# Attention and routing on one Trainium2 core: one group of batch 1's keys, not two, ahead of batch 0's routing, with minima and the router's rows on ACT

## The chip, the cores and the metric

The kernel runs on one core of a Trainium2 chip. The core has five engines that work beside each other, each through its own list in order: TensorE (PE, matmuls), VectorE (DVE), ScalarE (ACT), GpSimd (POOL) and SyncE (SP), which here only issues DMAs. They wait for each other on semaphores. The metric is the device time of one execution in microseconds (us).

## What is computed

One block of four layers on an input of 2 batches x 2048 rows x 128 columns: attention, a layer of eight experts, a convolution, and the same layer of experts again. Only the first two matter here:

```python
q = elu(q) + 1; k = elu(k) + 1
kv = jnp.einsum('bnhd,bnhm->bhdm', k, v)
k_sum = k.sum(axis=1)
out = jnp.einsum('bnhd,bhdm->bnhm', q, kv)
normalizer = jnp.einsum('bnhd,bhd->bnh', q, k_sum) + EPS
out = out / normalizer[..., None]
x = x + out @ Wproj.T + bproj
...
logits = jnp.clip(xf @ router_w.T, -CLAMP, CLAMP)
top_v, top_i = jax.lax.top_k(logits, 2)
pos = cumsum(onehot(top_i)) - 1
kept = pos < C
buf = buf.at[slot].set(xf[tokens])
```

The attention is linear: `kv` and `k_sum` of a batch need all keys of that batch before any query of it can be answered. The position of a row with its expert counts all rows before it, so the groups are routed in order.

## The kernel before

The 4096 rows lie in SBUF as X, in 8 groups of 512 rows (4 tiles of 128): groups 0 to 3 are batch 0, groups 4 to 7 batch 1. In the code `i` is the batch, `q` the group in it, `g` the group over both, `row(g)` gives (i, q), and `n = other(g)` is the group of batch 1 whose keys are made while group g is routed. Every engine's list is written out by hand as a sequence of calls of small functions; the functions of one step have their part on several engines:

- Keys of a group: DVE takes mean and variance (`key_moments`), POOL the root (`rsqrt`), DVE centres the rows (`key_rows`), PE transposes them (`turn_x`), ACT copies them (`copy_rows`), PE makes queries, keys and values (`keys`), ACT copies v (`copy_v`). phi(x) = elu(x) + 1 is max(x, 0) + exp(min(x, 0)): DVE takes the minima (`negatives`), ACT the exponentials (`exps`), DVE maximum and sum (`phis`). PE then adds k times v in a bank (`add_kv`).
- After a batch's last group DVE copies its sums (`states`). For each group PE multiplies the queries with them (`query`), DVE divides (`normalize`), PE transposes (`turn_att`), ACT copies (`copy_att`), PE projects (`project_att`), DVE adds the result to X (`attend`). POOL adds the projection's bias to X at some time in between (`add_bias`).
- Routing of a group: mean and variance (`route_moments`), root on POOL, centred rows (`route_rows`), transpose on PE (`turn_rows`), transposed copy with scale and shift on ACT (`turned`) and a twin of the rows (`copy_twin`), logits on PE (`router`), the choice of two experts on DVE (`choose`), an exponential of four columns on ACT (`gap_exp`), counts on PE (`count`), weights and slots on DVE (`place`). Then POOL writes row numbers (`number_rows`) and scatters the group's 2 x 512 rows into the experts' slots in DRAM, in 8 indirect DMAs (`scatter`).

Batch 0's keys come first, all four groups. Batch 1's keys are spread over the routing of batch 0: two groups of them are made before group 0 is routed, `other(g)` names the group made beside group g, for g = 0 and 1. Batch 1's `states` thus stand at the end of group 1's part of the loop, and the query of group 4 lies in group 2's part, ahead of its `place`. The loop over `ALL` groups is the same on PE, ACT, DVE and POOL.

When the last scatter has landed, SP loads the first expert's rows and PE begins the experts (`experts(0)`), so that the experts' stage, the convolution, the second routing (interwoven with the convolution, `r = 1`) and the second experts' stage follow. In the second routing the normalised rows are made by ACT already, with a `shift` = -mean x root that POOL multiplies (`scale_shift`). POOL also splits each expert's weights into a high and a low part (`split_weights`); the first two splits are done before the first scatters. The few lines that set the order around the change, on DVE:

```python
for g in ALL:
    n = other(g)
    route_rows(*row(g))
    if g + 1 in ALL:
        attend(*row(g + 1))
    if n:
        key_rows(1, n)
    if g + 1 in ALL:
        route_moments(chain, *row(g + 1), 0)
    choose(chain, *row(g), 0)
...
```

Of the kernel before, what the change touches and what calls it, by code (L numbers as in the profile page):

```python
# [24 lines left out]
def hybrid_block(nc, x, wqkvT, wprojT, bproj, wpe, bpe, stt, wfcT, gammaB, betaB,  # L25
# [42 lines left out]
    with ExitStack() as ctx:  # L68
# [65 lines left out]
        def carve(arena):  # L134
# [82 lines left out]
            "zero_rows", "zero_late", "x_in", "w_att", "w_conv", "consts_pool", "consts", "chain", "rooted",  # L217
# [75 lines left out]
        def other(g):  # L293

            return g + 2 if g + 2 < GPB else None
# [35 lines left out]
        def _(eng):  # L331
# [9 lines left out]
            eng.dma_start(X[:, 0:rt, :], x_v[:, 0:rt, :]).then_inc(s["x_in"], 16)  # L341
# [3 lines left out]
            for b in range(1, B):  # L345

                eng.wait_ge(s["x_in"], 16 * b)
                eng.dma_start(X[:, b * rt:(b + 1) * rt, :], x_v[:, b * rt:(b + 1) * rt, :])\
                   .then_inc(s["x_in"], 16)
# [98 lines left out]
        def _(eng):  # L448
# [145 lines left out]
            add_bias(0, GPB - 1)  # L594
            rsqrt("a", grp(1, 1))
            rsqrt("r", grp(0, 0, 0))
            rsqrt("a", grp(1, 2))
            for b in range(2):
                split_weights(0, b, 0)
            for g in ALL:  # L600
                if g + 1 in ALL:
                    rsqrt("r", grp(*row(g + 1), 0))
                if g + 3 < GPB:
                    rsqrt("a", grp(1, g + 3))
                if g < GPB:
                    add_bias(1, g)
                number_rows(*row(g), 0)
                scatter(*row(g), 0)
# [63 lines left out]
        def _(eng):  # L672
# [16 lines left out]
            def exps(i, q):  # L689
                eng.wait_ge(s["q_negs"], grp(i, q))  # L690
                eng.wait_ge(s["q_done"], grp(i, q) - 1)
                eng.activation(q_exp[:, :], q_neg[:, :], ACT.Exp).then_inc(s["q_exps"], 1)
                eng.wait_ge(s["k_negs"], grp(i, q))
                eng.wait_ge(s["k_done"], grp(i, q) - 1)
                eng.activation(k_exp[:, :], k_neg[:, :], ACT.Exp).then_inc(s["k_exps"], 1)
# [63 lines left out]
            copy_rows(1, 1)  # L759
            copy_v(1, 1)  # L760
            exps(1, 1)
# [42 lines left out]
            def normed(norm, to, tile_at, ready):  # L804
# [831 lines left out]
```

## Time and profile before

| what | value |
|---|---|
| three runs, median (lowest to highest) | 1050.64 us (1049.66 to 1051.97) |
| the profiled execution | 1051.09 us |
| its span, first to last instruction | 1049.2 us |
| mean granted clock of TensorE, share of full speed | 0.826 |
| busy in the span: PE, DVE, ACT, POOL | 795.2, 638.9, 303.2, 685.7 us |
| busy from 78 to 104 us, of 26 us: PE, DVE, ACT, POOL | 18.63, 19.68, 7.84, 15.87 us |
| busy from 130 to 156 us, of 26 us: PE, DVE, ACT, POOL | 16.73, 18.81, 4.20, 19.59 us |

All times within the execution count from the span's start. The keys of batch 0 take the first 39 us; the first routing's scatters run from 82 to 184 us; the first experts' stage begins at 190 us. A row of a timeline gives the start, the duration, the engine, the line of the kernel, the operation, output<-input, their sizes, how many instructions of the kind are merged in the row, and in brackets how long the engine was idle before, and what ended that. The tile called arena holds the many tiles of attention one after the other, so names there are told apart by the line.

### The profile page before, as it was taken

The numbers are of one execution on the slowest core, as the hardware profiler recorded it, in microseconds if no ns is written. First come the engines' busy times: TensorE is split into PE (matmuls) and PEld (weight loads), VectorE is DVE, ScalarE is ACT, GpSimd is POOL, SyncE is SP. The second block draws the span as 40 slices with busy tenths as digits, with TensorE's granted clock in tenths as the row PEclk, the third lists the DMA queues.
The fourth block names the chain that finished last, engine by engine and source line by source line (L and its number), as shares of the span: only waits on it lengthen the run. The fifth ranks groups of instructions, "written<-read, shape, count | busy, mean of one in ns | idle before, by whom it ended". The sixth has DMA issues, their size and how long they took to land. (4 is left out here: it accounts for less than half of the span.)

```text
span 1049.2 us, 15702 instructions
## 1 busy us (share of the span) xinstructions
PE 795.2 (76%) x5264; PEld 624.2 (59%) x5264; DVE 638.9 (61%) x1543; ACT 303.2 (29%) x592; POOL 685.7 (65%) x539
## 2 busy tenths in 40 slices
PE   4777651699999994589766768777863299999993
PEld 3656441699999991244332424253431299999993
DVE  5677777366554542598877879786864145455541
ACT  2222110344443431222131313121121144444340
POOL 5246777278877763376687768767544557788774
PEclk9877555799999996688888697777766599999997
DMA  9994121244544436745270716262502225554434
GB/s 187 209 194 131 59 66 46 59 80 83 85 81 82 84 31 131 94 52 84 37 106 24 105 32 93 54 72 62 69 25 91 72 27 105 95 95 84 81 31 101
DMA packets 102257, 86.55 MB, mean 82 GB/s; under 512 B 8304, under 2 KB 85744, under 8 KB 102128
## 3 DMA queue, kind: packets, MB, share of 16 engines
q1 hardware_dynamic: 75056, 66.70, 32.9%
q0 software_dynamic: 27136, 19.02, 13.4%
q8 instruction: 36, 0.59, 0.3%
q14 instruction: 29, 0.24, 0.1%
HBM read 48.41 MB, written 39.39 MB: 84 GB/s over the span
## 5 line engine op out<-in xcount | busy, mean ns | idle before, releaser
L555 POOL DMA_INDIRECT resid<-yb,send_at x160 | 252.1, 1576 | 92.3 <-DVE yb L1070 50.5
L1385 PE MATMUL bank<-xbT_hi,w_lo 128*128 128x256 f32 x640 | 195.7, 306 | 5.3 <-DVE xbT_lo L1051 4.9
L1387 PE MATMUL bank<-xbT_hi,w_hi 128*128 128x256 f32 x640 | 182.2, 285 | 0.0
L1386 PE MATMUL bank<-xbT_lo,w_hi 128*128 128x256 f32 x640 | 182.2, 285 | 0.0
L1060 DVE TENSOR_TENSOR hid<-silu_g,bank 128x512 f32<-128x512 f32 x160 | 109.9, 687 | 94.0 <-PE bank L1387 66.5
L1188 DVE TENSOR_TENSOR arena_w<-taps,arena 128x2048 f32<-128x2048 f32 x64 | 153.5, 2402 | 16.4 <-PE bank L1527 10.5
L1410 PE MATMUL bank<-w_sb,hid 128*128 128x128 f32 x1280 | 155.6, 275 | 0.0
L1410 PEld LDWEIGHTS bank<-w_sb,hid 128*128 128x128 f32 x1280 | 149.8, 192 | 0.0
L731 ACT ACTIVATE silu_g<-bank 128x512 f32<-128x512 f32 x160 | 94.2, 589 | 178.3 <-PE bank L1387 178.1
L517 POOL DMA_INDIRECT slots<-xf,scatter_at x64 | 85.7, 1338 | 70.9 <-DVE scatter_at L1043 47.8
L1385 PEld LDWEIGHTS bank<-xbT_hi,w_lo 128*128 128x128 f32 x640 | 123.3, 193 | 7.9 <-DVE xbT_lo L1051 6.5
L1386 PEld LDWEIGHTS bank<-xbT_lo,w_hi 128*128 128x128 f32 x640 | 124.0, 194 | 0.0
L1387 PEld LDWEIGHTS bank<-xbT_hi,w_hi 128*128 128x128 f32 x640 | 123.4, 193 | 0.0
L1527 PE MATMUL bank<-arena_w,pick 128*32 128x512 f32 x512 | 83.7, 732 | 13.3 <-DVE arena_w L1188 13.2
L1051 DVE TENSOR_TENSOR xbT_lo<-xbT,xbT_hi 128x256 fp32r<-128x256 f32 x80 | 54.4, 680 | 64.2 <-ACT xbT_hi L726 56.7
L517 POOL DMA_INDIRECT slots<-xf_twin,scatter_at x64 | 69.5, 1085 | 19.7 <-issue 19.7
L624 POOL TENSOR_TENSOR arena<-arena,stt_sb 128x512 f32<-128x512 f32 x32 | 65.5, 2045 | 23.6 <-DVE arena L1171 21.3
L1489 PE MATMUL bank<-gate_w,ci 128*128 128x512 f32 x64 | 46.5, 816 | 41.8 <-DVE arena L1171 33.1
L1070 DVE TENSOR_TENSOR yb<-bank,xb 128x256 f32<-128x256 f32 x80 | 33.8, 423 | 62.6 <-PE bank L1410 62.3
L723 ACT ACTIVATE xbT<-bank,betaF_sb,gammaF_sb 128x256 f32<-128x256 f32 x80 | 45.2, 565 | 68.3 <-PE bank L1379 68.3
L1379 PE MATMUL bank<-ident,xb 128*128 128x128 f32 x160 | 31.6, 280 | 39.0 <-DMA xb<-slots 39.0
L631 POOL TENSOR_TENSOR arena<-arena,e_max 128x512 f32<-128x512 f32 x32 | 54.9, 1725 | 3.9 <-PE bank L1499 3.9
(171 smaller groups left out, 1222.5 us busy)
## 6 DMA issues: line engine op xcount, KB each, us to landing
taps<-ci_pad SPq DMA_DIRECT2D x56, 268.0 KB, 9.5
slots<-arena_w SPq DMA_DIRECT2D x16, 650.0 KB, 14.0
xb<-slots SPq DMA_DIRECT2D x16, 650.0 KB, 6.7
w_sb<-w12T SPq DMA_DIRECT2D x16, 512.0 KB, 3.9
w_sb<-w3T SPq DMA_DIRECT2D x16, 256.0 KB, 4.4
resid<-X SPq DMA_DIRECT2D x16, 256.0 KB, 2.3
resid<-yb,send_at POOLq DMA_INDIRECT x160, 3.3
taps<-ci_pad SPq DMA_DIRECT2D x8, 267.5 KB, 15.4
```

What stands on the lines that cost most here:

```text
L517: eng.indirect_dma_start(slots[r], bass.IndirectOffsetOnAxis(scatter_at[p][:, n:n + 1], 0), (xf, xf_twin)[n % TOPK][p][:, n // TOPK, :], None,
L555: eng.indirect_dma_start(resid[r], bass.IndirectOffsetOnAxis(send_at[b][:, t:t + 1], 0), yb[b][:, t, :], None, compute_op=ALU.add).then_in ...
L624: eng.tensor_tensor(energy[j % 2][:, :, :], gated[j % 2][:, :, :], stt_sb[:, :, :], ALU.add).then_inc(s["energy_ready"], 1)
L631: eng.tensor_tensor(e_sub[j % 2][:, :, :], energy[j % 2][:, :, :], over(e_max[j % 2][:, :], 1, KP), ALU.subtract).then_inc(s["sub_ready"], 1)
L731: eng.activation(silu_g[f][:, :, :], bank[2 + f][:, :].rearrange("p (a n) -> p a n", a=2), ACT.Silu).then_inc(s["silu_ready"], 1)
L1060: eng.tensor_tensor(hid[n % 2][:, 2 * f:2 * f + 2, :], silu_g[f][:, :, :], bank[4 + f][:, :].rearrange("p (a n) -> p a n", a=2), ALU.mult)\
L1188: eng.tensor_tensor(prod[odd][:, :, :], taps[p][:, odd:D:2, 8 * g:8 * g + GN], over(eT[p][:, g, :], 1, 4), ALU.mult).then_inc(s["prod_read ...
L1385: eng.matmul(to, ws[1], xs[0], start=True, stop=False)
L1386: eng.matmul(to, ws[0], xs[1], start=False, stop=False)
L1387: return eng.matmul(to, ws[0], xs[0], start=False, stop=True)
L1410: mm = eng.matmul(bank[6 + q][:, C * t:C * (t + 1)], hid[q][:, a, P * t:P * (t + 1)], w3_sb[b][:, a, :], start=(a == 0), stop=(a == FT - 1))
L1527: mm = eng.matmul(bank[5][32 * n:32 * (n + 1), :], pick[:, o % 2, :], prod[o % 2][:, n, :], start=(o == 0), stop=(o == 7))
```

## The change

Batch 1's keys: one group of them, not two, is made before group 0 is routed; `other(g)` is now g + 1, so groups 1 to 3 of batch 1 are made beside the routing of groups 0 to 2. The lists of PE, ACT, DVE and POOL are rearranged around it: the query of group 1 and its division stand behind group 0's attention and its router statistics; within the loop PE makes a group's keys ahead of the next query; ACT runs the small exponential behind the keys' exponentials; at the border of the batches (`last_keys`, and `g + 1 == GPB`) the query of group 4 comes behind group 2's `place` and batch 1's `states`, and group 4's attention is added behind group 3's `choose`. Each minimum becomes a Relu of the negated bank on ACT, followed by an exponential of its negative. The router's normalised rows of the first routing are made by ACT with root and shift, as in the second, with two new waits for the shared root tile. A bias of batch 1 comes behind the scatters of its loop turn, a split of expert weights before and one after the first router root. X's first four tiles are loaded by a DMA of their own.

```diff
 def other(g):
-            return g + 2 if g + 2 < GPB else None
+            return g + 1 if g + 1 < GPB else None
...
-            eng.dma_start(X[:, 0:rt, :], x_v[:, 0:rt, :]).then_inc(s["x_in"], 16)
+            eng.dma_start(X[:, 0:GT, :], x_v[:, 0:GT, :]).then_inc(s["x_in"], 16)
+            eng.dma_start(X[:, GT:rt, :], x_v[:, GT:rt, :]).then_inc(s["x_rest"], 16)
...
+                if norm == "r":
+                    eng.wait_ge(s["xf_ready"], grp(i, q, r) - 1)
...
+            split_weights(0, 0, 0)
             rsqrt("a", grp(1, 1))
-            rsqrt("r", grp(0, 0, 0))
-            rsqrt("a", grp(1, 2))
-            for b in range(2):
-                split_weights(0, b, 0)
+            scale_shift("r", 0)
+            split_weights(0, 1, 0)
             for g in ALL:
                 if g + 1 in ALL:
-                    rsqrt("r", grp(*row(g + 1), 0))
-                if g + 3 < GPB:
-                    rsqrt("a", grp(1, g + 3))
+                    scale_shift("r", g + 1)
+                if g + 2 < GPB:
+                    rsqrt("a", grp(1, g + 2))
+                number_rows(*row(g), 0)
+                scatter(*row(g), 0)
                 if g < GPB:
                     add_bias(1, g)
-                number_rows(*row(g), 0)
-                scatter(*row(g), 0)
...
+                    eng.activation(neg[:, :], bk[:, :], ACT.Relu, scale=-1.0).then_inc(s[negs], 1)
+                    eng.wait_ge(s[negs], grp(i, q))
+                    eng.wait_ge(s[done], grp(i, q) - 1)
+                    eng.activation(exp[:, :], neg[:, :], ACT.Exp, scale=-1.0).then_inc(s[exps], 1)
...
             for g in ALL:
                 n = other(g)
+                route_rows(*row(g), 0)
+                if n:
+                    copy_rows(1, n)
                 turned(*row(g), 0)
                 copy_twin(*row(g), 0)
                 if n:
-                    copy_rows(1, n)
                     copy_v(1, n)
+                    exps(1, n)
                 gap_exp(*row(g), 0)
-                if n:
-                    exps(1, n)
                 if g + 2 in ALL:
                     copy_att(*row(g + 2))
...
+                eng.wait_ge(s["rstd_r"], grp(i, q, r) - 1)
                 moments(chain, "r", lambda j: tile_of(X, i, q, j), 1.0 + LN_EPS, LN_EPS * LN_EPS)
...
                 choose(chain, *row(g), 0)
-                if n:
-                    if n + 1 < GPB:
-                        key_moments(chain, 1, n + 1)
-                    negatives(1, n)
-                if g + 2 in ALL:
+                if g + 1 == GPB:
+                    attend(*row(g + 1))
+                    route_moments(chain, *row(g + 1), 0)
+                if n and n + 1 < GPB:
+                    key_moments(chain, 1, n + 1)
+                if g + 2 in ALL and not last_keys:
                     normalize(chain, *row(g + 2))
                 place(chain, *row(g), 0)
                 if n:
                     phis(1, n)
-                if n == GPB - 1:
+                if last_keys:
                     states(1)
+                    normalize(chain, *row(g + 2))
```

How instructions now stand on two engines is best seen in their lists. First PE, at the border of the batches, before: from the router's transpose of group 2 to the logits of group 3 (L1348 transposes router rows, L1355 is the router, L1322 the query, L1364 to L1368 the counts, L1331 the attention's transpose, L1340 the projection).

```order
L1348 MATMUL bank<-ident,xf 128x128 x4
L1355 MATMUL bank<-router_sb,xfT 128x8 x4
L1322 MATMUL bank<-arena 128x144 x4
L1364 MATMUL bank<-hits,before 128x32
...
L1368 MATMUL bank<-hits_before,ones 128x32
L1331 MATMUL bank<-ident,arena 128x128 x4
L1340 MATMUL bank<-wproj_sb,arena 128x128 x4
L1348 MATMUL bank<-ident,xf 128x128 x4
L1355 MATMUL bank<-router_sb,xfT 128x8 x4
```

And the same stretch of the changed kernel (L1334 router rows, L1341 router, L1279 and L1285 queries, keys and values, L1294 k times v, L1350 to L1354 counts, L1308 query, L1317 transpose, L1326 projection).

```order
L1334 MATMUL bank<-ident,xf 128x128 x4
L1341 MATMUL bank<-router_sb,xfT 128x8 x4
L1279 MATMUL bank<-arena,wqkv_sb 128x512
L1285 MATMUL bank<-wqkv_sb,arena 128x128 x8
L1294 MATMUL bank<-arena 128x129 x4
L1350 MATMUL bank<-hits,before 128x32
...
L1354 MATMUL bank<-hits_before,ones 128x32
L1294 MATMUL bank<-arena 128x129 x4
L1308 MATMUL bank<-arena 128x144 x4
L1317 MATMUL bank<-ident,arena 128x128 x4
L1326 MATMUL bank<-wproj_sb,arena 128x128 x4
L1334 MATMUL bank<-ident,xf 128x128 x4
```

The keys of batch 1's last group and the last k times v now stand between group 2's router and group 4's query, and the query has moved behind the counts, with its transpose and projection still ahead of group 3's router rows.

Second ACT, one turn of the loop that also makes keys, before (L707 the transposed copy, L764 the twin, L681 the copy of centred rows, L686 the copy of v, L713 the small exponential, L692 and L695 the keys' exponentials, L700 the attention's copy).

```order
L707 ACTIVATE xfT<-bank,betaF_sb,gammaF_sb 128x512
L764 ACTIVATE xf_twin<-xf 128x4x128
L681 ACTIVATE arena<-bank 128x512
L686 ACTIVATE arena<-bank 128x4x128
L713 ACTIVATE e_gap<-gap 128x4
L692 ACTIVATE arena<-arena 128x512
L695 ACTIVATE arena<-arena 128x512
L700 ACTIVATE arena<-bank 128x512
```

And the changed kernel (L768 the router's normalised rows, L698 and L701 Relu and exponential).

```order
L768 ACTIVATE xf<-X,shift_r,rstd_r 128x128 x4
L683 ACTIVATE arena<-bank 128x512
L713 ACTIVATE xfT<-bank,betaF_sb,gammaF_sb 128x512
L781 ACTIVATE xf_twin<-xf 128x4x128
L688 ACTIVATE arena<-bank 128x4x128
L698 ACTIVATE arena<-bank 128x512
L701 ACTIVATE arena<-arena 128x512
L698 ACTIVATE arena<-bank 128x512
L701 ACTIVATE arena<-arena 128x512
L719 ACTIVATE e_gap<-gap 128x4
L706 ACTIVATE arena<-bank 128x512
```

The small exponential has moved behind the four activations of the keys, and the normalised rows are the first of the turn.

## Rows read from the trace of the kernel before

**Rows 1.** The core's span: us, mean granted clock of TensorE.

```profile
core 0: 1049.2 us, clock 0.826
```

**Rows 2.** Timeline of POOL: first router root, bias, first scatters of groups, last scatter.

```profile
57.57 1.01 POOL L486 TENSOR_TENSOR rstd_r<-var_eps_r,minus_half 128x4 f32<-128x4 f32 x1 [11.23 <-DVE var_eps_r L910]
...
82.21 1.20 POOL L517 DMA_INDIRECT slots<-xf,scatter_at  x1 [3.44 <-issue]
...
93.41 1.26 POOL L586 TENSOR_TENSOR X<-X,bproj_sb 128x512 f32<-128x512 f32 x1
...
112.58 1.16 POOL L517 DMA_INDIRECT slots<-xf,scatter_at  x1 [1.74 <-DVE scatter_at L1043]
...
126.11 1.04 POOL L517 DMA_INDIRECT slots<-xf,scatter_at  x1 [0.90 <-POOL xf_twin L528]
...
183.16 0.97 POOL L517 DMA_INDIRECT slots<-xf_twin,scatter_at  x1 [0.30 <-issue]
```

**Rows 3.** Timeline of PE: the first matmul of the experts.

```profile
190.06 0.69 PE L1379 MATMUL bank<-ident,xb 128*128 128x128 f32 x2 [20.51 <-DMA xb<-slots]
```

**Rows 4.** Timeline of POOL: first root of all; a shift in the second routing.

```profile
9.80 1.05 POOL L486 TENSOR_TENSOR rstd_a<-var_eps_a,minus_half 128x4 f32<-128x4 f32 x1 [0.21 <-DVE var_eps_a L910]
...
484.68 0.20 POOL L497 TENSOR_TENSOR shift_r<-neg_mean_r,rstd_r 128x4 f32<-128x4 f32 x1
```

**Rows 5.** Timeline of DVE: pieces of keys, attention and routing.

```profile
17.47 0.69 DVE L934 TENSOR_SCALAR arena<-bank 128x512 f32<-128x512 f32 x1 [0.83 <-PE bank L1293]
...
65.57 2.14 DVE L915 TENSOR_SCALAR xf<-X,mv_r,rstd_r 128x128 f32<-128x128 f32 x4
...
79.47 0.16 DVE L1025 TENSOR_SCALAR den<-e_gap 128x4 f32<-128x4 f32 x1
...
81.09 0.69 DVE L943 SCALAR_TENSOR_TENSOR arena<-bank,arena 128x512 f32<-128x512 f32 x1
...
84.04 1.12 DVE L915 TENSOR_SCALAR arena<-X,mv_a,rstd_a 128x128 f32<-128x128 f32 x4
...
101.24 0.69 DVE L980 TENSOR_TENSOR X<-bank,X 128x512 f32<-128x512 f32 x1
...
104.02 0.19 DVE L1001 TENSOR_SCALAR logits<-bank 128x32 f32<-128x32 f32 x1 [0.50 <-PE bank L1355]
...
106.75 0.29 DVE L965 TENSOR_SCALAR arena<-bank 128x32 f32<-128x32 f32 x2
...
108.46 0.16 DVE L1025 TENSOR_SCALAR den<-e_gap 128x4 f32<-128x4 f32 x1
```

**Rows 6.** Timeline of ACT: copy of v, transposed copy, normalised rows (second routing).

```profile
23.90 0.60 ACT L686 ACTIVATE arena<-bank 128x512 f32<-128x512 f32 x1 [1.96 <-PE bank L1299]
...
102.08 0.78 ACT L707 ACTIVATE xfT<-bank,betaF_sb,gammaF_sb 128x512 f32<-128x512 f32 x1 [4.93 <-PE bank L1348]
...
486.08 1.64 ACT L806 ACTIVATE xf<-X,shift_r,rstd_r 128x128 f32<-128x128 f32 x4
```

**Rows 7.** Timeline of PE: keys, k times v, query, projection, router rows, router.

```profile
73.95 1.92 PE L1293 MATMUL bank<-arena,wqkv_sb 128*128 128x512 f32 x2
75.65 2.36 PE L1299 MATMUL bank<-wqkv_sb,arena 128*128 128x128 f32 x16
...
98.67 1.16 PE L1308 MATMUL bank<-arena 128*128 128x129 f32 x8 [2.16 <-DVE arena L947]
...
103.83 2.27 PE L1322 MATMUL bank<-arena 128*128 128x144 f32 x8
...
110.40 2.08 PE L1340 MATMUL bank<-wproj_sb,arena 128*128 128x128 f32 x8 [0.69 <-ACT arena L700]
...
112.88 1.12 PE L1348 MATMUL bank<-ident,xf 128*128 128x128 f32 x4 [0.40 <-DVE xf L915]
...
127.88 1.88 PE L1355 MATMUL bank<-router_sb,xfT 128*128 128x8 f32 x8 [0.87 <-ACT xfT L707]
```

**Rows 8.** Stretch of 26 us: busy time by engine, granted clock, DMA share, GB/s.

```profile
104.00:130.00 26.00, 15.61 (x76) 12.65 (x77) 19.73 (x103) 4.20 (x8) 19.39 (x23) 0.57 0.19 58
```

More of the change, by code:

```diff
@@ L216, in hybrid_block @@
         s = {n: sem(n) for n in (
-            "zero_rows", "zero_late", "x_in", "w_att", "w_conv", "consts_pool", "consts", "chain", "rooted",
+            "zero_rows", "zero_late", "x_in", "x_rest", "w_att", "w_conv", "consts_pool", "consts", "chain", "rooted",
             "var_a", "rstd_a", "xn_ready", "xnT_ready", "xnT_copied", "q_ready", "k_ready", "v_ready",
@@ L758, in _, with normed, route_rows @@
             copy_att(0, 1)
-            copy_rows(1, 1)
-            copy_v(1, 1)
-            exps(1, 1)
+            def normed(norm, to, tile_at, ready):
+                for j in range(GT):
+                    ins = eng.activation(to[:, j, 0:C], tile_at(j), ACT.Identity, scale=rstd[norm][:, j:j + 1],
+                                         bias=shift[norm][:, j:j + 1])
+                ins.then_inc(s[ready], 1)
+            def route_rows(i, q, r):
+                eng.wait_ge(s["rstd_r"], grp(i, q, r))
+                if rows_moved(i, q - 2, r):
+                    eng.wait_ge(scattered[q % 2], rows_moved(i, q - 2, r))
+                eng.wait_ge(s["xfT_ready"], grp(i, q, r) - 2)
+                normed("r", xf[q % 2], lambda j: tile_of(X, i, q, j), "xf_ready")
             def copy_twin(i, q, r):
@@ L802, in copy_inverse @@
                 eng.activation(z_inv[:, :], bank[7][:, :], ACT.Copy).then_inc(s["inv_copied"], 1)
-            def normed(norm, to, tile_at, ready):
-                for j in range(GT):
-                    ins = eng.activation(to[:, j, 0:C], tile_at(j), ACT.Identity, scale=rstd[norm][:, j:j + 1],
-                                         bias=shift[norm][:, j:j + 1])
-                ins.then_inc(s[ready], 1)
             def z_rows(i, q):
@@ L835, in _ @@
                 if late:
-                    route_rows(*row(g - 1))
+                    route_rows(*row(g - 1), 1)
                 if next_:
@@ L1117, in _ @@
             key_moments(chain, 1, 1)
-            negatives(1, 0)
+            attend(0, 0)
+            route_moments(chain, 0, 0, 0)
             normalize(chain, 0, 1)
-            attend(0, 0)
             phis(1, 0)
-            key_rows(1, 1)
-            route_moments(chain, 0, 0, 0)
-            key_moments(chain, 1, 2)
-            negatives(1, 1)
-            phis(1, 1)
             for g in ALL:
                 n = other(g)
-                route_rows(*row(g))
-                if g + 1 in ALL:
+                last_keys = n == GPB - 1
+                if g + 1 in ALL and g + 1 != GPB:
                     attend(*row(g + 1))
@@ L1464, in _ @@
                     add_kv(1, n - 1)
+                if g + 2 in ALL and not last_keys:
+                    query(*row(g + 2))
                 count(*row(g), 0)
+                if last_keys:
+                    add_kv(1, n)
+                    query(*row(g + 2))
                 if g + 2 in ALL:
                     turn_att(*row(g + 2))
-                if n == GPB - 1:
-                    add_kv(1, n)
             experts(0)
```

49 lines of the change are left out of this document (13 added, 36 removed).

## The prediction

> **What bounds the kernel now.** I read the span of the core first [rows 1], then the timeline of POOL over the first routing [rows 2], because the experts of the first stage cannot begin before its last scatter: TensorE's first expert matmul stood idle for 20.51 us until the gathered rows came back from memory [rows 3]. So what counts is when that last scatter ends, 183.16 + 0.97 = 184.1 us; all later stages are unchanged and move with it. Call S0 to S7 the start of the first scatter of each group of 512 rows. S0 is 82.2, S2 112.6, S3 126.1 [rows 2]. From S3 on POOL stands still for nothing but its own queue, 0.90 us before S3, and takes 184.1 - 126.1 = 58.0 us to the end. Between S2 and S3 it takes 13.5 us for eight scatters, one root, one bias and two iotas: POOL's own pace where a bias is in the cycle. Before S0, POOL is largely idle (11.23 us before the first root of the router's norm [rows 2]) and the path runs over DVE, ACT and PE. So there are two questions: how much earlier S0 becomes, and whether rows then arrive at POOL's pace.
>
> **Loading the first tiles apart: nothing.** DVE could take the first statistics sooner, but POOL had been idle for only 0.21 us when it took the first root [rows 4], and that root also waits for the six weight loads, now behind one issue more on SP's queue. At stake are 0.2 us down, and I allow 0.5 up; I take 0.
>
> **Minima on ACT, in the keys of batch 0: later by 1.5 us.** Removed from DVE are 16 instructions of 0.69 us [rows 5], which ran while it would have waited anyway. They come back on ACT at 0.60 for a copy of 512 columns out of a bank [rows 6], behind the copy of v, and each exponential waits for the one just before it. A group's two phis thus end two activations later, 1.2 us, plus what each costs in waiting for its own engine; part is hidden, since the next group's matmuls do not need them. Ends: 0 if all is hidden, 2.5 if it adds up over the groups; I take 1.5, nearer to one group's 1.2.
>
> The Trainium skill, "ScalarE: Activation LUTs", section "Rules for kernel authors", speaks against this edit: minima and the like belong on VectorE, per element up to about three times faster there (in bf16). Here the rows have fp32 out of a bank, 0.60 on ACT against 0.69 on DVE, so the trace does not bear it out; what three times would do is a rival below.
>
> **One group before the routing: S0 earlier.** Ahead of batch 0's first router statistics DVE no longer does the second attention division (1.71, from 106.75 to 108.46), two phis (1.2, from 79.47 + 1.62 on, two of 0.69 overlapping) and a centering (1.12) [rows 5]: 4.0 less, minus the 1.5 above, makes the root 2.5 us earlier. The normalised rows began 65.57 - 57.57 = 8.0 us after that root began [rows 2, 5], since statistics, minima and phis of group 1 stood between on DVE. On ACT they wait for the copy of the second attention transpose instead (division 1.71, transpose 1.12, copy 0.60): 3.3 us after the root, 4.7 sooner; and four activations take 1.64 against 2.14 [rows 5, 6], 0.5 sooner. Ready 7.7 us earlier, then. From there to S0 it was 82.2 - 67.7 = 14.5 us. Now: 2.25 until PE may transpose group 1's centred rows, which it has in front (projection 2.08, attention added 0.69 and centering 1.12, less the 1.64 beside them); transposes 1.12 + 1.12; transposed copy 0.78; router 1.88; queries, keys and values 4.1 (73.95 to 78.0); copy of v 0.60; four activations 2.4, because the routing's small exponential is now queued behind them; placing, 79.47 to the scatter at 82.21, 2.74 [rows 2, 5, 6, 7]: 17.0, or 2.5 more. **S0 = 82.2 - 7.7 + 2.5 = 77.0.** The two splits of expert weights, moved between the roots, fall into POOL's idle time; if the weights had not landed by then, the first router root would wait behind them.
>
> **S0 to S2: paced by the chain, not POOL.** The order listing shows ACT's small exponential behind four activations, three times. From one placing to the next, in order: placing 1.62, phis 1.2, attention added 0.69, centering 1.12, two transposes 2.24, transposed copy 0.78, router 1.88, queries to values 4.1, copy 0.60, four activations 2.4 [rows 5, 6, 7], and ten handovers of 0.05 (idle 0.87 around a copy of 0.78 leaves 0.09 for two [rows 6, 7]): 17.1 us. POOL alone would need 13.5 + 0.2 for the new multiplication [rows 2, 4], and once a further root. So S1 = 94.1 and S2 = 111.2, still 1.4 before the old one.
>
> **S2 to S3: the border of the batches.** This term decides. Before, batch 1's keys were complete one group earlier, so the border's query and division lay beside other work. Now they come after the placing of group 2, and PE's order puts batch 1's first projection ahead of turning group 3's rows. From that placing's end, 1.1 before S2 (81.09 to 82.21), all in a row: phis 1.2; k times v 1.16; query 2.27; division 1.71; transpose 1.12; copy 0.60; projection 2.08; transpose of the router's rows 1.12; copy 0.78; router 1.88; choosing 2.73 (104.02 to 106.75); attention added and statistics 2.3 (101.24 to 103.5); division 1.71; placing to scatter 2.74 [rows 2, 5, 6, 7]. That is 23.4; less 1.1, plus 0.7 for handovers: 23.0, against POOL's 13.7. **S3 = 134.2,** 8.1 later than before.
>
> TensorE's share in that is at 1.2 GHz, as in the stretch from 104 to 130 us, granted 0.57 [rows 8], full speed being 2.4. At 2.4 its 8.5 us of 1.2 GHz rows would lose half, 4.2. I take the slower level since this chain leaves PE idle between pieces, as there.
>
> **S3 to the end, and the sum.** 58.0, plus batch 1's last bias, moved behind S3, 1.26, plus 0.2 for each of three multiplications [rows 2, 4]: 59.9. The normalised rows take 1.64 on ACT against 1.12 on DVE, but begin at the same wait for the scatter two groups before, so POOL stays the pace. End: 134.2 + 59.9 = 194.1 against 184.1, **10.0 us later**. The profiled execution took 1051.1 us (span 1049.2 [rows 1]) and would take 1061.1; it lay 0.45 above the median of three runs, so the forecast is 1050.6 + 10.0 = 1060.6. The second routing gets two new waits (statistics for the last root, the root for the last rows); both are met an iteration earlier: 0.
>
> **The rivals.**
> 1. *POOL never waits* (faster): the early start is kept if the border's chain fits in POOL's cycle. 77.0 + 14.9 + 13.7 + 13.7 + 59.9 = 179.2, 4.9 earlier: 1045.7. For it: POOL waited 0.90 us or less from S3 on. Against it: 23.0 must lose 9.3, and the faster clock gives only 4.2. Chance 0.08.
> 2. *TensorE at 2.4 GHz throughout*: S0 sooner by half the projection, 76.0; cycles of 14.9 and 13.9 (the transposes, router and part of the keys at half); border 18.8: 76.0 + 14.9 + 13.9 + 18.8 + 59.9 = 183.5, 0.6 earlier: 1050.0, no change. Against it: 0.57 granted. Chance 0.10.
> 3. *ACT becomes the bound*: were a minimum there to take three times DVE's 0.69, about 2.1, each group's pair would add 3.0; for the last key group, S0 and two cycles 12: 1072.6. The page named above would have it so in the extreme; 0.60 speaks against. Chance 0.04.
>
> **How the numbers follow.** My forecast has the remaining 0.78. A difference of 0.2%, 2.1 us, is about what a measurement of this kernel can tell. Faster: rival 1 and a little of rival 2, 0.10; within: the rest of it and the forecast's near edge, 0.09; slower: 0.81. Low end 1052: half the gain of the faster clock (2.1 at the border, 3 in the cycles) and the keys hidden (1.5), with S0 another 2 earlier. High end 1066: keys 1.0 later, each cycle 1.5 longer by slower matmuls, border 1.5 longer.
>
> **What would show it.** Right: first scatter near 77, an idle of some 9 us on POOL ahead of the fourth group's scatters, ended by DVE, and PE's query, projection and router in a row behind one another there; last scatter's end near 194. Wrong: POOL without waits over 2 us between groups 2 and 3 (then rival 1), a granted clock near 1.0 from 77 to 134 us (rival 2), or activations out of a bank well above 0.60 (rival 3).

## The result, and the profile after

The changed kernel takes 1065.68 us (median of 4 runs, 1063.91 to 1067.76) against 1051.04 for the kernel before in the same comparison: ratio 1.0141, 95% interval 1.0118 to 1.0164. It is 14.6 us slower; 10.0 were forecast, and 1065.68 lies just inside the range of 1052 to 1066; two of the four runs lie above it. The profiled execution is the one of 1067.76.

The core's span after (us, mean granted clock of TensorE), which answers to [rows 1]:

```profile
core 0: 1066.0 us, clock 0.822
```

POOL's timeline after (start and duration in us, engine, line, operation, output<-inputs; in brackets the idle time before it and what ended that), which answers to [rows 2]: the first scatters of groups 0 to 3 with the first router root and the root at the border of the batches.

```profile
57.15 1.01 POOL L496 TENSOR_TENSOR rstd_r<-var_eps_r,minus_half 128x4 f32<-128x4 f32 x1 [6.32 <-DVE var_eps_r L915]
...
79.94 1.20 POOL L520 DMA_INDIRECT slots<-xf,scatter_at  x1 [5.10 <-issue]
...
98.87 1.04 POOL L520 DMA_INDIRECT slots<-xf,scatter_at  x1 [4.50 <-DVE scatter_at L1033]
...
115.77 1.04 POOL L520 DMA_INDIRECT slots<-xf,scatter_at  x1 [4.13 <-DVE scatter_at L1033]
...
135.48 1.04 POOL L496 TENSOR_TENSOR rstd_r<-var_eps_r,minus_half 128x4 f32<-128x4 f32 x1 [8.43 <-DVE var_eps_r L915]
...
139.53 1.04 POOL L520 DMA_INDIRECT slots<-xf,scatter_at  x1 [2.52 <-DVE scatter_at L1033]
...
198.28 0.97 POOL L520 DMA_INDIRECT slots<-xf_twin,scatter_at  x1 [0.30 <-issue]
```

Read it by the gaps. S0 to S3 are the starts of the first scatters of groups 0 to 3, and a cycle is the time from one of them to the next. Before, POOL waited 0.90 us ahead of S3 and 1.74 ahead of S2 [rows 2], and 3.33 ahead of S1:

```profile
98.23 1.04 POOL L517 DMA_INDIRECT slots<-xf,scatter_at  x1 [3.33 <-DVE scatter_at L1043]
```

Now it waits 8.43 for the statistics and 2.52 for the places ahead of S3, both from DVE, and 4.50 and 4.13 ahead of S1 and S2. Against the forecast (us):

| | before | forecast | after |
|---|---|---|---|
| S0 | 82.21 | 77.0 | 79.94 |
| S0 to S1 | 16.02 | 17.1 | 18.93 |
| S1 to S2 | 14.35 | 17.1 | 16.90 |
| S2 to S3 (border) | 13.53 | 23.0 | 23.76 |
| S3 to last scatter's end | 58.02 | 59.9 | 59.72 |
| last scatter's end | 184.13 | 194.1 | 199.25 |
| from there to the span's end | 865.1 | 865.1 | 866.8 |

Thus 15.1 of the 16.8 us by which the span grew lie in the first routing. The first expert matmul still waits for gathered rows, 19.98 us against 20.51 [rows 3], so the experts did move with the last scatter.

The border on PE after, which answers to [rows 7]: k times v, query, transpose, projection, router rows, router, one behind the other.

```profile
116.21 2.09 PE L1294 MATMUL bank<-arena 128*128 128x129 f32 x8 [5.09 <-DVE arena L945]
118.83 2.29 PE L1308 MATMUL bank<-arena 128*128 128x144 f32 x8 [0.53 <-DVE arena L955]
...
123.00 1.11 PE L1317 MATMUL bank<-ident,arena 128*128 128x128 f32 x4 [1.89 <-DVE arena L969]
...
124.80 2.07 PE L1326 MATMUL bank<-wproj_sb,arena 128*128 128x128 f32 x8 [0.69 <-ACT arena L706]
126.67 1.06 PE L1334 MATMUL bank<-ident,xf 128*128 128x128 f32 x4
128.60 1.88 PE L1341 MATMUL bank<-router_sb,xfT 128*128 128x8 f32 x8 [0.87 <-ACT xfT L713]
```

TensorE's granted clock over the first two cycles, the border and the rest of the routing (stretch, length, busy PE, granted clock, DMA share, GB/s). From the border on it is 0.50, the lower of the two levels, as [rows 8] suggested:

```profile
79.94:98.87 18.93, 13.48 (x70) 0.66 0.14 42
98.87:115.77 16.90, 9.27 (x49) 0.72 0.16 49
115.77:139.53 23.76, 14.42 (x59) 0.50 0.11 33
139.53:199.25 59.72, 25.08 (x116) 0.50 0.18 58
```

The start, on DVE after: batch 0's states, and the centering of batch 1's first group, which takes 3.28 us, against 1.12 in [rows 5].

```profile
40.74 0.28 DVE L952 TENSOR_TENSOR arena<-bank,same_head 128x128 f32<-128x128 f32 x1
...
44.98 3.28 DVE L920 TENSOR_SCALAR arena<-X,mv_a,rstd_a 128x128 f32<-128x128 f32 x4
```

And POOL beside it, where the first split of expert weights now stands:

```profile
44.21 1.04 POOL L580 CAST w_hi<-w_sb 128x1024 fp32r<-128x1024 f32 x1 [1.04 <-DMA w_sb<-w3T]
45.33 2.34 POOL L582 TENSOR_TENSOR w_lo<-w_sb,w_hi 128x1024 fp32r<-128x1024 f32 x1
```

### The profile page after: what moved, and what is told of

It is laid out like the page before. It is cut to its first block and busy times, and to the rows that moved or that the text cites. A ratio compares the mean times of both kernels' runs of the same rounds, so it can differ in the third digit from the quotient of the medians.

```text
span 1066.0 us, 15738 instructions
## 1 busy us (share of the span) xinstructions
PE 796.7 (75%) x5264; PEld 625.2 (59%) x5264; DVE 622.6 (58%) x1495; ACT 325.5 (31%) x640; POOL 685.8 (64%) x547
```

## The experiments

All kernels below start from the changed kernel unless the text says otherwise. A ratio is to the kernel before, 95% interval behind it. "Last scatter" is the end of the last scatter of the first routing: 184.13 before, 199.25 after.

### 1. The border

Edit of the first run: in batch 0's last turn (group 3) PE turns and routes group 3's rows first; batch 1's last k times v goes between the two, and its first query, transpose and projection, which stood ahead of them, come behind. DVE's division and ACT's copy move along.

```
+                border = g + 1 == GPB
-                if g + 1 in ALL:
+                if g + 1 in ALL and not border:
                     project_att(*row(g + 1))
...
                 turn_rows(*row(g), 0)
+                if border:
+                    add_kv(1, g)
                 router(*row(g), 0)
...
+                if border:
+                    query(*row(g + 1))
...
+                if border:
+                    turn_att(*row(g + 1))
+                    project_att(*row(g + 1))
```

> Edit: the changed kernel, but group 3 is routed beside the border of the batches, not behind it: PE turns group 3's rows and makes its logits ahead of group 4's query and projection, ACT makes its rows ahead of copying group 4's attention, DVE chooses and places group 3 before it adds group 4's attention. Theory A (the border chain on DVE, PE and ACT decides): from the first scatter of group 2 to that of group 3 it was 23.8 us, now 16 to 17, POOL waiting some 3 us for group 4's variance in place of 8.4 + 2.5; the last scatter ends near 192 instead of 199.25, the total is 7 us less than the changed kernel's. Rival B (POOL's own list or the scatters' landing set the pace there): 23 to 24 us as before, total within 1 us.

Measured: 1058.34 us, ratio 1.0073 (1.0048 to 1.0098). The border takes 17.25 us, 6.5 less; the second cycle takes 1.4 more, the first 1.7 less, at a granted clock of 0.70 in place of 0.66. The last scatter ends at 192.19, 7.1 sooner. POOL at the border, which now waits 3.54 and 0.90 us:

```profile
130.09 1.04 POOL L496 TENSOR_TENSOR rstd_r<-var_eps_r,minus_half 128x4 f32<-128x4 f32 x1 [3.54 <-DVE var_eps_r L917]
...
132.52 1.03 POOL L520 DMA_INDIRECT slots<-xf,scatter_at  x1 [0.90 <-POOL xf_twin L531]
```

What follows: half of the loss is the order at the border, not the lead itself. Another order with the same lead gives 7 us of it back.

Second run: the lead of two groups comes back (and before's order of the lists), all else of the change stays.

```
-            return g + 1 if g + 1 < GPB else None
+            return g + 2 if g + 2 < GPB else None
```

> Edit: two groups of batch 1's keys ahead of the routing again, with the lists in the order of the kernel before; minima and router rows stay on ACT, first tiles apart, bias behind the scatters. Theory A (the lead is what costs): S2 to S3 falls back to 13.7 to 15 us, the first scatter comes at 82 to 85, the last ends at 186 to 188, total 2 to 4 us over the kernel before. Rival C (minima and router rows on ACT, or the bias behind the scatters, are what costs): the last scatter still ends past 194, total over 1060.

Measured: 1051.82 us, ratio 1.0010 (0.9992 to 1.0028), the same as before. S0 is 83.79, S2 to S3 13.69, and the last scatter ends at 185.21, sooner than theory A had it. The lead, the border it makes and the lists written for it (the small exponential's place on ACT among them) cost 14.0 of the 15.1 us; the other parts together cost 1.1 in the order of the kernel before. It does not follow that each of them costs nothing, as the next runs show.

### 2. The split of expert weights

Edit: the first split goes behind the first router root instead of ahead of it.

```
-            split_weights(0, 0, 0)
             rsqrt("a", grp(1, 1))
             scale_shift("r", 0)
-            split_weights(0, 1, 0)
+            split_weights(0, 0, 0)
```

and the second into the first turn of the loop.

> Edit: the changed kernel with the two splits of expert weights behind the first and second router root on POOL. In the changed kernel the first split ran from 44.2 to 47.7 and DVE's centering of four tiles beside it took 3.28 us instead of 1.1. Theory D (POOL's split slows DVE, and all behind it moves): the centering takes 1.1 to 1.3, the first scatter comes 2 us sooner (77.9), the total is 2 us under the changed kernel. Rival (the border sets the end whatever comes before): first scatter 2 sooner, total unchanged.

Measured: 1064.64 us, ratio 1.0126 (1.0097 to 1.0155). S0 is 76.92, 3.0 sooner, and the last scatter ends at 196.29, also 3.0 sooner. DVE's centering, and POOL's split:

```profile
44.23 1.11 DVE L921 TENSOR_SCALAR arena<-X,mv_a,rstd_a 128x128 f32<-128x128 f32 x4
```

```profile
55.39 1.03 POOL L580 CAST w_hi<-w_sb 128x1024 fp32r<-128x1024 f32 x1
```

The centering is back at 1.11 us. In the traces with the split in its early place the centering took 2.55 to 3.99 us, by how much of the split lay beside it: 2.55 where it began at 44.98 and the split ended at 46.69, 3.99 where it began at 42.42 and the split ran from 42.84 to 46.33. In four more with the split behind the root it took 1.10 or 1.11. PE could turn the centered rows only after all four pieces. From batch 0's states to the attention added it went 40.74 to 54.77 in the changed kernel and 39.70 to 51.80 here, 1.93 us faster; the other 1.0 is that the states themselves came sooner, in the same code. The medians show 1.0 of the 3.0, and their intervals overlap, so they do not tell theory D from its rival; the scatters of the trace do. The remaining 2 are within what later stages vary by (below).

### 3. The minima and the small exponential

Edit: the minima go back to DVE, ahead of the exponentials on ACT.

```
+                eng.tensor_scalar(q_neg[:, :], at_q[:, :], 0.0, None, ALU.min).then_inc(s["q_negs"], 1)
...
-                    eng.activation(neg[:, :], bk[:, :], ACT.Relu, scale=-1.0).then_inc(s[negs], 1)
```

> Edit: the changed kernel with the minima back on DVE, two exponentials per group on ACT, all else kept. Theory A: the keys of batch 0 end 2.2 us sooner, the third cycle (where the small exponential was last, 5.7 us of wait on DVE) gains 1.2, the cycles before it nothing since the division was last there: total 3 to 4 us under the changed kernel. Rival C (ACT is the bound): all cycles fall by 2 or more and the total by 8 or more.

Measured: 1059.13 us, ratio 1.0069 (1.0046 to 1.0092). The last scatter ends at 194.75, 4.5 sooner: 0.35 at S0, 1.96 and 1.46 in the two cycles, 0.69 at the border. Theory A foresaw the second cycle but gave the first nothing (the next run shows where its gain lies), and the median, 6.6 under the changed kernel's, fell by more than its 3 to 4. The states came 2.7 sooner, at 38.04, but S0 gained little of it. The centering, now earlier, met the split in full, and PE's matmuls of keys and values took 3.01 us, against 1.95 in the changed kernel, ahead of the projection for which the attention's sum then waited 1.30 us more:

```profile
42.42 3.99 DVE L916 TENSOR_SCALAR arena<-X,mv_a,rstd_a 128x128 f32<-128x128 f32 x4
...
50.14 3.01 PE L1294 MATMUL bank<-wqkv_sb,arena 128*128 128x128 f32 x16
...
54.08 0.69 DVE L983 TENSOR_TENSOR X<-bank,X 128x512 f32<-128x512 f32 x1 [1.30 <-PE bank L1335]
```

Edit of the next run: on ACT the small exponential goes ahead of the four activations, nothing else.

```
                     copy_v(1, n)
-                    exps(1, n)
                 gap_exp(*row(g), 0)
+                if n:
+                    exps(1, n)
```

> Edit: in the changed kernel ACT issues the small exponential of the routing (from gap to e_gap) ahead of the next keys' four activations, not behind them; nothing else. Theory A (read from the trace of the changed kernel: in the first two cycles DVE's placing starts right behind the division, which ended last; only in the third did it wait, 5.71 us, for e_gap): S0, S1-S0 and the border stay within 0.5 us, S2-S1 falls from 16.9 to about 15, the last scatter of the first routing ends about 2 us sooner (197), median near 1063.5. Rival B (the forecast's count: the four activations, 4 x 0.6 us, lie in every cycle): S1-S0 and S2-S1 each fall by about 2.4 and the last scatter ends 5 us sooner (194), median near 1061. Rival C (what releases ACT's exponentials only swaps places): no cycle changes by over 0.5.

Measured: 1062.05 us, ratio 1.0091 (1.0069 to 1.0113). S0 is 80.57, the cycles take 16.94 and 14.46, the border 22.73, and the last scatter ends at 194.42. Both cycles fell, by 2.0 and 2.4, and the sum, 4.8 sooner, is B's; but in the first cycle B's cause is not there, and A had given that cycle nothing. In the changed kernel the placing of the third group (the one that S2 belongs to) stood 5.71 us for the exponential:

```profile
94.63 0.29 DVE L963 TENSOR_SCALAR arena<-bank 128x32 f32<-128x32 f32 x2 [1.60 <-PE bank L1308]
...
113.24 0.17 DVE L1015 TENSOR_SCALAR den<-e_gap 128x4 f32<-128x4 f32 x1 [5.71 <-ACT e_gap L719]
```

and here 3.00, so that S1 to S2 fell by 2.4 as A has it:

```profile
93.29 0.29 DVE L964 TENSOR_SCALAR arena<-bank 128x32 f32<-128x32 f32 x2 [1.12 <-PE bank L1309]
...
109.44 0.17 DVE L1016 TENSOR_SCALAR den<-e_gap 128x4 f32<-128x4 f32 x1 [3.00 <-ACT e_gap L719]
```

In the first cycle the division waited for PE's query in both kernels (1.60 and 1.12), and the placing followed it without a wait, so the small exponential was not what ended last there. The 2.0 us by which that cycle fell lie in PE's rows, whose stretch was granted 0.80 in place of 0.66. In the changed kernel the projection, the first transposes and the keys and values took

```profile
78.69 1.72 PE L1326 MATMUL bank<-wproj_sb,arena 128*128 128x128 f32 x8 [0.69 <-ACT arena L706]
82.53 1.11 PE L1272 MATMUL bank<-ident,arena 128*128 128x128 f32 x4 [2.12 <-DVE arena L920]
...
88.95 3.62 PE L1285 MATMUL bank<-wqkv_sb,arena 128*128 128x128 f32 x16
```

and here

```profile
79.33 1.16 PE L1327 MATMUL bank<-wproj_sb,arena 128*128 128x128 f32 x8 [0.69 <-ACT arena L706]
82.55 0.66 PE L1273 MATMUL bank<-ident,arena 128*128 128x128 f32 x4 [2.06 <-DVE arena L921]
...
88.14 3.24 PE L1286 MATMUL bank<-wqkv_sb,arena 128*128 128x128 f32 x16
```

With the router's transposes (1.06 to 0.60) and k times v (1.26 to 1.06) that is 2.05 us. The border's 1.0 lies in k times v likewise, 1.16 us for 2.09. In the run with the minima on DVE these matmuls took the same times as here to 0.02 us, so its 1.96 in the first cycle and its 0.69 at the border lie there too. Six traces with one group of lead line up so: 0.66 with 18.93 and 18.92 us, 0.70 with 17.21, 0.80 with 16.94, 16.96 and 16.97. What decides between these clocks wasn't isolated.

Third run: the kernel before, with only the minima moved to ACT.

```
-                negatives(0, q)
...
+                    eng.activation(neg[:, :], bk[:, :], ACT.Relu, scale=-1.0).then_inc(s[negs], 1)
```

> Edit: the kernel before with all minima on ACT, and nothing else of the change. Theory A (chains read from the traces): batch 0's states 1.5 to 2.6 us later than the 38.28 of the kernel before, S0 2 to 3 us later, but the first cycle shorter by about 1.5, since DVE no longer stands still in front of the minima; last scatter 0.5 to 1.5 us later, median within 0.2% of before. Rival B (what the forecast took: 1.5 us at the start, nothing back): last scatter 1.5 us or more later and no shorter cycle, median 1052 to 1054. Rival C (an activation out of a bank costs three times DVE's 0.69): last scatter over 8 us later.

Measured: 1051.15 us, ratio 1.0006 (0.9993 to 1.0018). The states came at 40.07, 1.8 later, S0 at 82.69, only 0.5 later, the cycles shrank by 0.3, 0.1 and not at all, and the last scatter ended at 184.28. Theory A was right on the states and the median, not on S0 or the first cycle. So the minima on ACT cost nothing by themselves in before's order. Between the states and S0 DVE is spared its minima and the waits in front of them, which fits what came back there but was not isolated. In the order of one group's lead, where a group's keys lie on the path of each cycle, taking them back is worth 4.5, of which the first cycle's 2.0 and the border's 0.7 came with faster matmuls.

### 4. The first tiles loaded apart

The kernel before with this part alone.

```
+            eng.dma_start(X[:, 0:GT, :], x_v[:, 0:GT, :]).then_inc(s["x_in"], 16)
+            eng.dma_start(X[:, GT:rt, :], x_v[:, GT:rt, :]).then_inc(s["x_rest"], 16)
```

> Edit: the kernel before with the first group's tiles loaded by a transfer of their own, and nothing else of the change. Theory A (the rest of batch 0's tiles still has to come before the second group's statistics, so the start gains only at the first root): first root 0.25 us sooner, S0 between 81.7 and 82.3, median 1050 to 1052, the same as before. Rival B (the expert weights, issued some 4 us sooner, meet the routing's transfers): S0 the same but the last scatter over 1 us later. Rival C: they start the experts sooner, and the time from the last scatter to the end falls by over 1 us.

Measured: 1050.61 us, ratio 0.9987 (0.9975 to 1.0000). First root at 9.55 instead of 9.80, S0 81.97, last scatter 183.91, 865.1 and 866.2 us from there to the end. The statistics began at 4.46 instead of 8.09, but POOL had its own work until 9.55:

```profile
4.46 0.87 DVE L905 BATCH_NORM_STATS2 stats_a<-X 128x6 f32<-128x128 f32 x4
...
10.64 1.11 DVE L916 TENSOR_SCALAR arena<-X,mv_a,rstd_a 128x128 f32<-128x128 f32 x4 [4.27 <-POOL rstd_a L487]
```

Of 3.6 us, 0.25 reach the first centered rows. This part is worth nothing that can be measured.

### 5. The parts put together

One group of lead, with the border's order of the first run, late splits and the minima on DVE at once:

> Edit: the changed kernel with one group of lead kept, and three things undone together: group 3 is routed beside the border, the first split of the expert weights comes behind the router's first root, the minima are on DVE. Theory A (the three losses add): border 16 to 17, S0 about 76.5, cycles 17 and 15.5, last scatter ends at 184 to 186 (199.25 less 7.1, 3.0 and 4.5), median 1049 to 1052, the same as before. Rival B (they share the same waits): last scatter at 188 or later, median 1054 or more.

Measured: 1050.89 us, ratio 0.9995 (0.9983 to 1.0008). The border takes 15.62, S0 is 76.68, and the last scatter ends at 184.40. 7.1 + 3.0 + 4.5 = 14.6 would give 184.7: the three losses add, and with them undone the kernel with one group of lead is as fast as the kernel before, no faster. What it gains at S0 (5.5 us) goes in its cycles and the border (4.1 us) and in the scatters after S3 (1.7).

Two groups of lead, both splits behind the roots as before, minima on DVE; of the change the tiles apart, the router's rows on ACT and the biases behind the scatters are left:

> Edit: two groups of batch 1's keys ahead of the routing again, in the order of the kernel before, minima back on DVE, both splits of the first expert weights behind the last root of the keys; what is left of the change is the first tiles loaded apart and the router's normalised rows on ACT. Theory A (the three losses, lead, minima, early split, are separate, and the rows on ACT gain what the forecast worked out for them, about 1 us a group until POOL's issue is the bound): S0 80 to 81, against 82.2 before and 83.8 in the run with the lead alone undone; cycles 14.4, 13.7, 13.7 as in that run; last scatter ends at 181 to 182, 2 to 3 us under before's 184.1; median 1047 to 1049. Rival B (the rows on ACT gain nothing, POOL's issue of scatters is the floor): last scatter at 184 to 185, median 1051, the same as before.

Measured: 1046.19 us, ratio 0.9952 (0.9936 to 0.9968), faster than both kernels. S0 is 78.04, the cycles take 16.18, 13.67 and 13.67, and the last scatter ends at 181.21, as theory A has it, though S0 came 2 us sooner and the first cycle took 1.8 more. Rival B's times are out. With the same parts, two groups of lead in the order of the kernel before thus end the last scatter 3.2 us before one group in its own order (184.40).

Against the run with the tiles apart alone S0 is 3.9 sooner and the last scatter 2.7, but that is not the router's rows alone. From the start of the first router root to the end of its rows it takes 8.83 us instead of 10.15: 1.3 are theirs. Another 0.7 lie ahead of that root, and 1.9 between the rows and S0, where TensorE was granted 0.98 in place of 0.73 (65.4 to 76 us here, 67.4 to 80 there). PE's query there, first in the run with the tiles apart, then here:

```profile
71.62 2.27 PE L1325 MATMUL bank<-arena 128*128 128x144 f32 x8
```

```profile
68.18 1.23 PE L1320 MATMUL bank<-arena 128*128 128x144 f32 x8
```

Whether the rows on ACT bring the faster clock about isn't shown. The first cycle stood for two minima:

```profile
87.75 0.69 DVE L941 TENSOR_SCALAR arena<-bank 128x512 f32<-128x512 f32 x1 [1.15 <-PE bank L1291]
89.40 0.69 DVE L944 TENSOR_SCALAR arena<-bank 128x512 f32<-128x512 f32 x1 [0.96 <-PE bank L1297]
```

Two attempts to take that away. Batch 1's minima on ACT, batch 0's on DVE:

> Edit: as the run with two groups of lead, splits late and all minima on DVE, but only batch 0's minima stay on DVE; batch 1's, which are made beside the routing, are on ACT. Theory A (where the minima run costs in the keys of batch 0, on the path to S0, and helps in the routing, where DVE stands still before each of them for TensorE and the division and the placing queue behind them): S0 77 to 79, first cycle 14.4 as in the first run with two groups of lead, not 16.2; last scatter ends at 179 to 180, some 1.8 us sooner than with all minima on DVE; median near 1044.5. Rival B (POOL's issue is the floor already, and the first cycle's gain is given back in the second and third): last scatter at 181, median 1046, as with all on DVE. Rival C (the activations delay the copy of the attention's transpose, and S0 with it): S0 81 or later, median 1048 or more.

Measured: 1049.04 us, ratio 0.9977 (0.9966 to 0.9988). S0 is 80.73, the cycles take 13.88, 16.04 and 13.67, and the last scatter ends at 184.00. The first cycle shrank as A says, but S0 came 2.7 later, C's direction, and the second cycle grew: A's sum is out. TensorE's granted clock in these two cycles was 0.96 and 0.50:

```profile
80.73:94.61 13.88, 8.48 (x67) 0.96 0.19 59
94.61:110.65 16.04, 10.65 (x47) 0.50 0.16 50
```

And the placing ahead of the minima:

```
-                if n:
-                    negatives(1, n)
                 if g + 2 in ALL:
                     normalize(chain, *row(g + 2))
                 place(chain, *row(g), 0)
+                if n:
+                    negatives(1, n)
```

with the counts ahead of the keys on PE and the small exponential ahead of the copy of v on ACT.

> Edit: as the run with two groups of lead, splits late and all minima on DVE, but in each step of the routing the division and the placing stand ahead of the next keys' minima on DVE, the counts ahead of the keys' matmuls on PE, and the small exponential ahead of the copy of v on ACT. Theory A (in that run's first cycle the placing stood behind two minima that waited for PE, from 87.75 to 90.0): S0 about 1 us sooner (77), first cycle 13.7 to 14.4 in place of 16.18, the later cycles at POOL's pace, last scatter ends at 178 to 179.5, median near 1043.5. Rival B (PE now waits for the counts before the keys, and the keys come late in their place): the second or third cycle rises to 15 or more and the last scatter ends at 181 or later, median 1046 or more.

Measured: 1047.17 us, ratio 0.9966 (0.9950 to 0.9981). In the trace theory A's pieces came, S0 even sooner than it says: S0 is 76.30, the cycles take 13.83, 13.67 and 13.66, the last scatter ends at 177.11, 7.0 sooner than before, and POOL no longer waits over 0.91 us between them. The first cycle was granted 1.00, where the run that it starts from had 0.65:

```profile
90.13 1.04 POOL L520 DMA_INDIRECT slots<-xf,scatter_at  x1 [0.90 <-DVE scatter_at L1042]
...
103.80 1.04 POOL L520 DMA_INDIRECT slots<-xf,scatter_at  x1 [0.91 <-DVE scatter_at L1042]
```

The profiled execution took 1042.72, the lowest of its nine; their median shows 3.4 of the 7 us and misses A's 1043.5. Whether it beats the run that it starts from (0.9952) is therefore not settled; both beat the kernel before.

## Why the prediction was right in its direction, and where it was short

Step by step, on the profiled execution; it was to take 1061.1 and took 1067.76. The differences: S0 +2.9, first cycle +1.8, second -0.2, border +0.8, tail -0.2, later stages +1.7, around the span -0.1. Of that, 2.1 is how far the profiled execution lay above its own median. The direction and the term that decides were reasoned out. That the median fell inside the range, by 0.3 us, was partly luck: its upper end made room for later keys and slower matmuls, both of which came, but not for the split's 1.93 us.

1. **S0, 77.0 forecast, 79.94.** Two terms failed.
   - *Minima on ACT, +1.5 (0 to 2.5).* In this execution the states came 2.46 later, with the first root 0.25 sooner. Over six traces with batch 0's minima on ACT the mean is 40.3, over seven with them on DVE 38.3: 2.1 later, inside the range but 0.6 above the value taken.
   - *"The two splits of expert weights ... fall into POOL's idle time".* They did, and POOL lost nothing by it; DVE did. The step priced the engine that the split runs on and not the one beside it. It cost 1.93 us. The rows already held a sign: the 2.14 us of the router's rows in [rows 5], taken as their price, were spent beside the second split of the kernel before, and later in that trace the same operation took 1.11 to 1.15 where POOL neither split nor added a bias.
   - So the first router root came at 57.15, 0.4 us earlier than before instead of 2.5.
   - The next step stood: from the root to the end of the normalised rows 57.15 to 62.10, 4.95 us, where 3.3 + 1.64 was worked out. From the rows to S0 it took 17.84 against 17.0; there the query and its division ended last, not the small exponential, which was done at 76.61. Without the split S0 was 76.92.

   The second split before, the rows on ACT after, where the 4.95 shows, and the division that waits for the query:

```profile
64.52 2.35 POOL L579 TENSOR_TENSOR w_lo<-w_sb,w_hi 128x1024 fp32r<-128x1024 f32 x1
```

```profile
60.46 1.64 ACT L768 ACTIVATE xf<-X,shift_r,rstd_r 128x128 f32<-128x128 f32 x4
...
75.49 0.29 DVE L963 TENSOR_SCALAR arena<-bank 128x32 f32<-128x32 f32 x2 [1.97 <-PE bank L1308]
```

2. **The cycles, 17.1 each.** The second, 16.90, went as worked out: the small exponential behind the four activations ended last. In the first the forecast named the wrong end: keys, k times v and the next query on PE ended last, and its 18.93 came with a granted clock of 0.66; its 16 matmuls of keys and values took 3.62 us where 2.36 was used [rows 7]. In the run with the small exponential ahead, granted 0.80, it took 16.94, close to the 17.1, but by that other end: the query ended last there as well.
3. **The border, 23.0 forecast, 23.76.** This was the term that decides, and it held, nearly piece by piece. The row that was off most is k times v: 1.16 in [rows 7] is from a faster stretch, here it took 2.09 at 0.50. DVE's copy of batch 1's states (0.44) stood in no term, and the choosing and placing took some 0.4 less than worked out; in all, with smaller differences, 0.8 more. The first two runs show cause and size: with the order alone mended 7.1 us come back, with the lead and its lists undone 14.0. Most of that is not the lead itself: with the minima on DVE, the split late and the border mended, one group ends the last scatter only 3.2 us behind two.
4. **Tail, 59.9: 59.72.** POOL's pace, as forecast.
5. **Second routing's waits, 0.** From the last scatter to the span's end it took 866.8, 1.7 more than before. But over all runs that stretch varies from 863.5 to 867.0, and runs with the two new waits stand at both ends. No cost of the waits is shown; the 1.7 was not predictable from one trace.
6. **Rival 1** fell: POOL waited 11 us at the border. **Rival 2** fell: 0.66, 0.72, 0.50 and 0.50. **Rival 3** fell: out of a bank the Relu took 0.58 to 0.60 us and the exponential behind it 0.63, and with the minima alone on ACT the time did not change. So the Trainium skill's rule in "ScalarE: Activation LUTs", "Rules for kernel authors", that such operations belong on VectorE, is not borne out for these 512 fp32 columns; what did cost was the order that the longer chain on ACT sits in (in the second cycle, where the small exponential stands behind it, 1.5 us came back with the minima on DVE and 2.4 with the small exponential ahead).

ACT's activations and small exponential in the second cycle:

```profile
111.80 0.58 ACT L698 ACTIVATE arena<-bank 128x512 f32<-128x512 f32 x1
112.41 0.63 ACT L701 ACTIVATE arena<-arena 128x512 f32<-128x512 f32 x1
112.95 0.19 ACT L719 ACTIVATE e_gap<-gap 128x4 f32<-128x4 f32 x1
```

## What to carry to other kernels

Running ahead by fewer units makes the start earlier once, but each unit of lead removed puts its whole chain between two scatters later: work the chain out from placing to placing, and at the seam of two batches first. When work moves into one engine's idle time, look at what the neighbouring engine does in those microseconds. And a part that costs nothing alone (the minima on ACT: 1.0006) may cost 4.5 us in the order that the rest of the change makes, so test parts both ways: added alone, and taken away. When a cycle changes length, compare its matmuls' durations and the granted clock before giving the edit the credit.

## What was not expected of the hardware

**DVE slowed down beside POOL.** Besides the centering (1.1 us alone, 2.55 to 3.99 beside the split), a sum of 8 columns took 1.76 us instead of 0.17 while POOL added a bias:

```profile
89.68 1.76 DVE L1010 TENSOR_TENSOR hits_before<-hits_before,hit_sum 128x8 bf16<-128x8 bf16 x1
```

```profile
90.11 1.29 POOL L589 TENSOR_TENSOR X<-X,bproj_sb 128x512 f32<-128x512 f32 x1
```

It ended at 91.44, POOL's at 91.40. POOL's own time stayed as it is elsewhere (2.34 and 1.29), and it was DVE that took longer. The trace of the kernel before has it too: a copy of 4 columns, 0.17 elsewhere, took 1.77 beside the bias that ran from 109.33 to 110.59, in the placing for which POOL waited ahead of S2 (1.74 us [rows 2]).

```profile
108.87 1.77 DVE L1027 COPY xf<-prob 128x4 f32<-128x4 f32 x1
```

The Trainium skill says why that may be, in "GPSIMD Engine Reference", "Specifications": GpSimd shares its SBUF interfaces with VectorE, and VectorE's instructions in a two-port mode or with two SBUF inputs contend with it. The trace agrees for both kinds: by the Trainium skill's "VectorE: DVE Perf Modes", "The perf-mode tier table", a one-tensor fp32 operation within SBUF, as the centering is, can run in such a mode, and the sum has two SBUF inputs. Had the forecast used that rule, the split would have had a term in the sum; the rule gives no size, and [rows 5] had one (2.14 against 1.12).

**TensorE's clock differed from cycle to cycle** between orders of nearly the same work: 0.66 to 0.80 in the first cycle with one group of lead, 0.96 and then 0.50 in two neighbouring cycles of the run with the minima divided. In the first cycle with one group of lead, 0.80 in place of 0.66 was worth 2.05 us (section 3). What decides it in these stretches stays open.
